# Cross attention with semantic bias: maxima by rows, unnormalised exponentials by columns, sums by a product with ones, keys and values made up front

### What is the reference?

```python
q, k_text, v_text = x @ Wq, text @ Wk, text @ Wv          # 256x320, 77x320, 77x320 per batch
ip_k, ip_v        = ip @ Wk_ip, ip @ Wv_ip                # 43x320 per batch
text_out = softmax(q_h @ k_h.T * scale) @ v_h             # per head, D = 16
text_probs = softmax(q @ k_text.T * scale)                # over all 320 channels
sem = (text_probs @ text) @ ip.T * scale                  # 256x43, shared by the heads
fused = q_h @ ip_k_h.T * scale + 0.5 * sem
ip_out = (softmax(fused) * spatial_mask[:, None]) @ ip_v_h
out = (text_out + ip_out) @ Wout + bout + x
```

### Which lines change?

The row form keeps the maxima alone (two bfloat16 parts, four rows of `qpack`). The column form takes exponentials that are not normalised; the sums come from a product of the same exponentials with a matrix of ones, laid out like the numerators, then Ln and Exp(-x) on ScalarE give the reciprocals and VectorE multiplies. The numerators go to DRAM and come back with the text and the ip half of each head on the same partitions, where GpSimd masks and adds them. Keys stay up front, but values and token products of all batches are now made in iteration 0, the values going through DRAM. Products that use half of the array's rows or columns (third chunk of queries and keys, third block of the text logits, the two halves of the projection, the semantic term of the columns) are placed in pairs on different halves. The Fori loop is unrolled. Iterations still overlap three pairs.

```diff
 def rows(...)                      # the same logits in row form, ten units of two banks
-    maxima -> m_neg; row_exps = SQ + m_neg; Exp; two sums; Ln; m_neg - ln; three bf16 parts
+    maxima -> m_neg; two bf16 parts   (TENSOR_REDUCE of text and of ip, out of SQ2)

-def columns(j, q, n):
-                for i in range(2):
-                    pe.matmul(ST[i][0:TOK, :]..., sel_t, sempack[q ^ 1][:, S * u:S * (u + 1)]...broadcast_to((P, 2, S)))
-                    for k in range(2):
-                        mm = pe.matmul(ST[i][0:TOK, S * k:S * (k + 1)], kpack[...], qpack[...])
+def columns(p, s):
+                for u in range(2):
+                    for j in range(2):
+                        pe.matmul(ST[u][0:TOK, S * j:S * (j + 1)], kpack[...], qpack[...])
+                for u in range(2):
+                    there, sel = (slice(64, TOK), sel_a) if u == 0 else (slice(0, N), sel_b)
+                    pe.matmul(ST[u][there, :]..., sel, sempack[p % 3][:, S * u:S * (u + 1)]...broadcast_to((P, 2, S)))

-def value_products(j, q, n):         # waits for masked; 4 products, 32 columns each
-                    mm = pe.matmul(NU[32 * i:32 * (i + 1), 0:S], v_sb[...][:, e, HG * c + i, :], pt[n % 2][:, i, :])
+def value_products(p, s):            # waits for exped
+                        mm = pe.matmul(NZ[32 * g:32 * (g + 1), at], ones[u], pt[s % 2][u][:, S * j:S * (j + 1)])
+    ...
+                        mm = pe.matmul(NU[32 * g:32 * (g + 1), at], v_sb[p % 2][u][:, 2 * D * h:2 * D * (h + 1)],
+                                       pt[s % 2][u][:, S * j:S * (j + 1)])

-def mask_probs(...): pt * mask on POOL (DVE for the last pair), 10 per pair
-def products_out(...): hs <- NU on ACT, 6 per pair
+def reciprocals(p, m):               # ACT, 5 per pair
+                act.activation(rec[n % 2], NZ[:, :], ACT.Ln).then_inc(ln_done, 1)
+                act.activation(rec[n % 2], rec[n % 2], ACT.Exp, scale=-1.0).then_inc(r_done, 1)
+def normalise(p, m):                 # DVE, 5 per pair
+                dve.tensor_tensor(nums[...], NU[:, :], rec[n % 2], ALU.mult).then_inc(nu_done, 1)
+def numerators_out(p, c):            # SP, 3 per pair: 512, 512, 256 KB
+                    sp.dma_start(hd01[2 * p + c].rearrange("k r q -> r k q"), nums[cc % 2])
+def numerators_in(p, c):
+                    sp.dma_start(both[cc % 2], hd01[2 * p + c].rearrange("k r (m q) -> (r m) k q", m=2))
+def hidden(p, c):                    # POOL, 3 per pair: both[:, 1] *= mask; hs = both[:, 0] + both[:, 1]

-def values(j, q, i, nxt):            # 3 per pair, 4 matmuls of 320 columns each
+def values(n):                       # 16 in all, in iteration 0; out on ACT, to DRAM, back by load_values

+def queries(p), queries_last(p):     # third slice of rows and third chunk on halves of the array
-                for c in range(CHUNKS):       # project: 3 matmuls of 128 rows for each of 4 tiles
-                    mm = pe.matmul(b[:, 0:C], hs[:, c, P * t:P * (t + 1)], wout_sb[:, c, :])
+                for kb in range(5):           # 5 pairs of matmuls of 64 rows for each of 2 pairs of tiles
+                    for u in range(2):
+                        mm = pe.matmul(PJ[u][:, 0:C], hs[half, kb, P * t:P * (t + 1)], wout_sb[half, kb, :])

+START = "Q K0 K1 K2 L G0 K3 T K4 S K5 K6 K7 K8".split()
+FILL = ["K9", "K10", "K11 G1", "G2 G3 V0", "V1 V2 V3", "V4 V5", "V6 V7 V8", "V9 V10", "V11 V12 V13", "V14 V15"]
```

More of the change, by code:

```diff
@@ L166, in xattn_kernel @@
         pT_sb = sb("pT_sb", [T, Q2], F32)
[L169 to L176, removed]
+        m_neg = sb("m_neg", [P, 2, TILES, H], F32)
+        m_parts = sb("m_parts", [P, TILES, 2, 2, H], BF16)
@@ L189, in xattn_kernel @@
[L189 to L194, removed]
+        NU, NZ = bank("NU"), bank("NZ")
+        d_xw = [sem(f"d_xw{k}") for k in range(3)]
@@ L220, in xattn_kernel @@
+        ST_OF = [8, 16, 20]
         block = ctx.enter_context(nc.Block())
         def need(eng, s, value):
[L224 to L255, removed]
+            if value > 0:
+                eng.wait_ge(s, value)
@@ new lines, in kinds, with parts_of_k, parts_of_q @@
+        def kinds(i):
+            return i < PAIRS, 0 <= i - 1 < PAIRS, 0 <= i - 2 < PAIRS, i + 1 < PAIRS
+        def parts_of_k(n):
+            g, c = divmod(n, 3)
+            if c < 2:
+                return [kp01[:, c, part, KT * g:KT * (g + 1)] for part in range(3)], KT
+            return [kp2[:, part, 2 * TOK * g:2 * TOK * (g + 1)] for part in range(3)], 2 * TOK
+        def parts_of_q(p, c):
+            if c < 2:
+                return [q01[:, c, part, :] for part in range(3)], Q2
+            return [q2[p % 2][:, part, :] for part in range(3)], S
@@ L257, in _, with unit @@
+        def unit(r):
+            u, r = divmod(r, 5)
+            if r < 4:
+                return u, 2 * u + r % 2, r // 2
+            return u, 2 * u, 2
         @block.sync
         def _(sp):
[L259 to L263, removed]
@@ L302, in _ @@
-            sp.dma_start(ctx_sb[1][:], ctxT[1]).then_inc(d_ctx, 16)
-            sp.wait_ge(s_low, 1)
-            sem_row(1)
-            sp.wait_ge(k_low, 3 * GROUPS)
-            def iteration(j, q, fin, old, cur, nxt):
-                more = nxt and (not isinstance(j, int) or j + 2 < PAIRS)
-                if fin:
-                    need(sp, o_done, TILES * (j - 1))
-                    sp.dma_start(out[j - 2], ob).then_inc(d_out, 16)
-                if old:
-                    sp.dma_start(xr_sb[:], xr[j - 1]).then_inc(d_xr, 16)
+            for k in range(3):
+                sp.dma_start(xT_sb[:, k, :], xT[0, :, k]).then_inc(d_xw[k], 16)
@@ new lines, in pack_queries @@
+            def pack_queries(p, c):
+                need(sp, q_low, 3 * p + c + 1)
+                for s in range(SLOTS):
+                    rows = slice(D * s, D * (s + 1))
+                    if c < 2:
+                        sp.dma_start(qpack[p % 2][rows, 8 * c:8 * c + 8, :],
+                                     q01[:, c, Q_PART[s], :]).then_inc(d_qp[c], 16)
+                    else:
+                        for e in range(2):
+                            sp.dma_start(qpack[p % 2][rows, 16:20, S * e:S * (e + 1)],
+                                         q2[p % 2][64 * e:64 * (e + 1), Q_PART[s], :]).then_inc(d_qp[c], 16)
@@ L342, in _ @@
-            run(sp, iteration)
+                    pack(i + 1, 2)
+                    semantic_row(i + 1)
+            for i in range(PAIRS + 2):
+                iteration(i)
             sp.wait_ge(d_out, 16 * PAIRS)
@@ L346, in _, with queries @@
         def _(pe):
+            def queries(p):
+                need(pe, d_xT, 16 * p)
+                need(pe, mT_done, 2 * (p - 1))
+                need(pe, pT_done, p)
+                need(pe, s_rest, p)
+                for c in range(2):
+                    for k in range(2):
+                        if p == 0 and c == 0:
+                            pe.wait_ge(d_xw[k], 32)
+                        pe.matmul(PJ[c], wq_sb[:, k, P * c:P * (c + 1)], xT_sb[:, k, :], start=(k == 0), stop=False)
+                if p == 0:
+                    pe.wait_ge(d_xw[2], 32)
+                for c in range(2):
+                    half = slice(64 * c, 64 * (c + 1))
+                    pe.matmul(PJ[c], wq_sb[half, 2, P * c:P * (c + 1)], xT_sb[half, 2, :],
+                              start=False, stop=True).then_inc(q_mm, 1)
@@ new lines, in queries_last @@
+            def queries_last(p):
+                need(pe, q_rs, 3 * p + 1)
+                for k in range(3):
+                    for u in range(2):
+                        half = slice(64 * u, 64 * (u + 1))
+                        rows = half if k == 2 else slice(0, P)
+                        mm = pe.matmul(PJ[0][half, 0:S], wq_sb[rows, k, 256:320], xT_sb[rows, k, S * u:S * (u + 1)],
+                                       start=(k == 0), stop=(k == 2), skip_group_check=True)
+                mm.then_inc(q_mm, 1)
@@ new lines, in keys @@
+                b = ST[n % 2]
+                if n == 0:
+                    pe.wait_ge(d_wk, 16)
+                if c < 2:
+                    ps = b[:, 0:KT].rearrange("p (b t) -> p b t", t=TOK2)
+                    cols = slice(P * c, P * (c + 1))
+                    for e in range(2):
+                        at = 0 if e == 0 else TOK + N
+                        for k in range(KC):
+                            text = ctx_t[:, k, 4 * T * g:4 * T * (g + 1)].rearrange("p (b e t) -> p b e t", e=2, t=T)[:, :, e, :]
+                            pe.matmul(ps[:, :, at:at + T], wk_sb[:, k, cols], text,
+                                      start=(k == 0), stop=(k == KC - 1), skip_group_check=True)
@@ new lines, in keys, with token_products @@
+                mm.then_inc(k_mm, 1)
+            def token_products(g):
+                need(pe, g_done, g - 1)
+                pe.wait_ge(d_ctx[g], 32)
+                b = (NU, NZ)[g % 2]
+                for j in range(4):
```

(164 more changed lines are left out.)

1172 lines of the change are left out of this document (535 added, 637 removed).

### What did one profiled run look like?

One profiled execution on the slowest core, in us unless ns is written; L12 is line 12 of the kernel. 1 busy time (PEld: TensorE's weight loads), 2 busy tenths in 40 slices (PEclk: granted clock), 3 DMA queues, 4 the chain that ended last, 5 costly groups with the idle time before them and its releaser, 6 DMA issues. The chain is left out here.

```text
span 534.3 us, 10342 instructions
## 1 busy us (share of the span) xinstructions
PE 457.2 (86%) x3440; PEld 282.7 (53%) x3440; DVE 368.0 (69%) x655; ACT 308.9 (58%) x977; POOL 256.1 (48%) x157
## 2 busy tenths in 40 slices
PE   4989976789989997899859986999899988875976
PEld 3658743544746563466436653556465745542534
DVE  0122379979988898489837987489668965896461
ACT  0333438558954894369715982479547953693350
POOL 6332320036775476347716493447744773375040
PEclk9999988899999999799979998899799978999898
DMA  8797204714273246304650358124731462110021
GB/s 320 237 205 166 93 5 98 153 45 147 64 144 90 101 104 139 103 7 153 123 147 21 124 98 163 59 96 103 128 119 61 125 105 58 57 64 9 1 98 50
DMA packets 48208, 55.91 MB, mean 105 GB/s; under 512 B 20990, under 2 KB 39774, under 8 KB 48142
## 3 DMA queue, kind: packets, MB, share of 16 engines
q1 hardware_dynamic: 48156, 55.23, 40.8%
HBM read 23.61 MB, written 5.24 MB: 54 GB/s over the span
## 5 line engine op out<-in xcount | busy, mean ns | idle before, releaser
L239 POOL TENSOR_TENSOR pt<-pt,mask_sb 120x1024 f32<-120x1024 f32 x70 | 165.1, 2361 | 98.5 <-ACT pt L626 98.5
L626 ACT ACTIVATE pt<-ST 120x512 f32<-120x512 f32 x160 | 89.9, 632 | 41.8 <-PE ST L498 41.6
L374 PE MATMUL PJ<-xT_sb,wq_sb 128*128 128x512 f32 (+1 forms) x144 | 73.3, 649 | 8.1 <-DMA xT_sb<-xT 8.1
L777 DVE TENSOR_TENSOR weights_exps<-SQ,m_neg 128x616 f32<-128x616 f32 (+1 forms) x128 | 78.2, 653 | 2.2
L641 ACT ACTIVATE weights_exps<-LG,m_neg 128x77 f32<-128x77 f32 (+1 forms) x256 | 75.7, 336 | 4.5 <-DVE m_neg L762 4.1
L632 ACT ACTIVATE weights_exps<-weights_exps 128x960 f32<-128x960 f32 x64 | 66.4, 1038 | 18.7 <-DVE weights_exps L777 18.5
L761 DVE TENSOR_REDUCE m_neg<-SQ 128x8 f32<-128x616 f32 x64 | 50.8, 794 | 29.1 <-PE SQ L451 26.5
L493 PE MATMUL ST<-sempack,cbs 128*120 128x512 bf16 x160 | 64.9, 406 | 5.7 <-DMA qpack<-mT_sb 5.7
L931 POOL TENSOR_TENSOR q_parts<-rest,q_parts 128x512 bf16<-128x512 f32 (+1 forms) x24 | 27.8, 1157 | 81.9 <-ACT q_parts L619 81.8
L498 PE MATMUL ST<-qpack,kpack 103*120 103x256 bf16 x320 | 64.1, 282 | 0.0
L514 PE MATMUL NU<-pt,v_sb 120*32 120x256 f32 x640 | 52.0, 397 | 11.9 <-POOL pt L239 8.7
(11 more groups left out here) (71 smaller groups left out, 682.3 us busy)
## 6 DMA issues: line engine op xcount, KB each, us to landing
qpack<-q_parts SPq DMA_DIRECT2D x96, 128.0 KB, 4.5
xT_sb<-xT SPq DMA_DIRECT2D x8, 768.0 KB, 6.6
kpack<-k_parts SPq DMA_DIRECT2D x96, 60.0 KB, 3.7
xr_sb<-xr SPq DMA_DIRECT2D x8, 640.0 KB, 5.2
out<-ctx_hs_ob SPq DMA_DIRECT2D x8, 640.0 KB, 3.2
ctx_hs_ob<-ctxT SPq DMA_DIRECT2D x4, 960.0 KB, 5.4
ctx_sb<-ctxT SPq DMA_DIRECT2D x8, 480.0 KB, 3.7
qpack<-q_parts SPq DMA_DIRECT2D x48, 64.0 KB, 2.5
```

Of the source, the lines that this page charges most:

```text
L239: eng.tensor_tensor(pt[n % 2][:, :, :], pt[n % 2][:, :, :], mask_sb[0:TOK, :].unsqueeze(1).broadcast_to((TOK, HG, S)), ALU.mult).then_inc( ...
L374: mm = pe.matmul(PJ[1][0:nr, :], wq_sb[:, k, P * c:P * c + nr], xT_sb[:, k, :], start=(k == 0), stop=(k == 2))
L626: act.activation(pt[n % 2][:, 2 * i:2 * i + 2, :].rearrange("p h q -> p (h q)"), ST[i][0:TOK, :], ACT.Exp).then_inc(exped, 1)
L777: done = dve.tensor_tensor(row_exps[r % 2][:, :, t0:t1], b[:, :, t0:t1], m_neg[:, kind, at].unsqueeze(2).broadcast_to((P, 2 * HG, t1 - t0) ...
```

### What were the times without the change?

| | before |
|---|---|
| time, median of 3 runs | 537.25 us |
| profiled execution, its own span | 534.3 us |
| TensorE (PE) busy | 457.2 us, 86% |
| VectorE (DVE) busy | 368.0 us, 69% |
| ScalarE (ACT) busy | 308.9 us, 58% |
| GpSimd (POOL) busy | 256.1 us, 48% |
| moved by DMA | 55.91 MB, queue q1 40.8% of 16 engines |

### What was expected?

TensorE was taken to bound the kernel. 537 us minus 35 of its work, minus 20 of waits, plus 8 of tail gave 490; the unrolled loop and better filled start brought it to 484, range 452 to 514.

### Faster or slower?

The kernel now needs 9.0% more time.

The changed kernel takes 586.66 us (median of 4 runs, 584.37 to 589.58) against 536.54 us for the kernel before in the same runs: a ratio of 1.090, 95% interval 1.084 to 1.095. It is slower by 9%. The profiled execution spans 586.1 us.

A forecast was written before the change was run, and what follows sets the result against it.

The forecast's parts named there:

- What the change takes off the other three is off the path.: VectorE, ScalarE and GpSimd: most of the subtractions, row exponentials, row sums and block masking removed would only remove waits.
- The sum of TensorE's work, minus 35 us.: TensorE over the run: savings on values, queries, column semantic product, projection and keys, against the added product with ones; together minus 35 us.
- values: TensorE's value products: 64 float32 products in place of 96, 61.0 us becoming about 41, minus 20.
- semantic product of the columns: On TensorE, run in pairs on different columns of the array: half of 64.9 us, minus 32.
- product with ones: On TensorE, an added product that doubles the value products: plus 52 us.
- queries: On TensorE, from 9 full products per pair to 6.5: minus 20 us.
- keys and projection together: On TensorE, the projection (10 slots for 12) and the third chunk of the keys: about minus 15 us.
- I count 20 us as real waits that go.: Of 77 us with no matmul recorded, 20 us are waits that go, part of them in 63 to 111 us.
- the very mechanism: In-order queue: three numerator trips each delaying packing 5 us, iteration 58 us or more, about 570 us; slower given 0.06.
- Iteration 54.2 to 45.: Each later iteration shortens from 54.2 to about 45 us, as values and token products of all pairs move into iteration 0.
- Start 125 us.: The start lengthens from 111 to about 125 us, with values and token products of all pairs in iteration 0.
- Tail, plus 8 us.: Last pair: reciprocal, multiplication, two DMA trips, mask and sum in series before its projection, about plus 8 on 43.8 us.

### Why was the prediction wrong?

The forecast was 484 us (452 to 514), with 0.90 for faster; measured were 586.7, outside the range and on the other side of the kernel before. Its sum took 35 us off TensorE's work and 20 us off its waits. In the profiles TensorE's busy time fell by 8 us and the rest of the span, in which it waits, grew by 60.

The main cause is the order of work in SyncE's single DMA queue, closed to a loop with TensorE. The change put three trips of the numerators to DRAM and back per pair into the queue that also packs the next pair's operands (the DMAs that gather queries and keys into `qpack` and `kpack`), and doubled the DMAs that pack the third chunk of heads (24 for 12, because its halves now lie on different partitions). Starting one takes SyncE 0.64 us. The last numerators of a pair stood behind them, and their write then took 9.3 us to land (median) where it took 4.3 to 4.5 in the runs that moved either kind of DMA away; the projection waited for those numerators, and the next packing waited for steps behind the projection: 63.8 us an iteration where there had been 54.2. Three runs show it. With the trips issued from GpSimd's queue, same bytes and same matmuls, the kernel took 548.4 us. With twelve of the 48 packing DMAs of a pair issued from ScalarE's queue it took 537.7 us. With the trips and those twelve left out it took 497.1 us.

The Trainium skill says in "DMA: Bandwidth & Descriptors", section "Anatomy of one DMA — SWDGE (gpsimd) path", that the DMA engines do not wait on semaphores and that any such wait happens on the issuing sequencer before dispatch. The trace of the changed kernel agrees, for SyncE's queue: the read back of the last numerators, issued at 329.39 us, is the first instruction after the write issued at 318.75, and nothing else was issued in the 10.6 us between, in which the write landed.

Point by point:

- **"What the change takes off the other three is off the path."** Nothing speaks against it: with 177 us off VectorE, 101 off ScalarE and 130 off GpSimd the kernel was slower. No run takes only their work off.
- **The sum of TensorE's work, minus 35 us.** Near in sum once the long stalls are out: with the trips and the twelve packing DMAs left out its busy time was 423.9 us, 33 less than the 457.2 before. In the changed kernel itself it was 448.8, only 8 less, with the same matmuls at a lower granted clock (mean 0.889 for 0.959). By group, in the changed kernel: values 61.0 to 37.5 us (forecast minus 20, measured minus 23.5); semantic product of the columns 64.9 to 34 (as forecast); product with ones 53.3 (forecast 52); queries 73.3 to 63.3 (forecast minus 20, measured minus 10); keys and projection together minus 9 (forecast minus 15). The projection got nothing in the changed kernel, 60.7 for 60.9 us, but 48.9 us in the run that took 497.1 us, where the granted clock was higher.
- **"I count 20 us as real waits that go."** This is the step that failed: in place of 20 us less there were 60 us more in which TensorE is not busy. Its two largest waits, 41.6 us before the projection and 33.2 before the fifth unit of the row form, are new. Waits were counted only as something the change removes. The forecast named the very mechanism (trips and packing in one in-order queue, 58 us an iteration or more, 570 us) and gave all of "slower" 0.06; the only figure it set beside it was the mean DMA share of 0.42. Such a share says nothing of the order: in the kernel after it is 0.55 in a middle iteration, and the loop closed all the same. What was not counted is the number of DMAs that SyncE starts for a pair, 48 of packing and 6 of trips where there had been 36 of packing, and where in this order each result is due.
- **Iteration 54.2 to 45.** The middle ones came to 62 to 66 us; with the trips and the twelve packing DMAs left out, to 47.0.
- **Start 125 us.** It was 115.2. Keys, values and token products of all pairs filled it well: TensorE was busy for 103.4 us of it.
- **Tail, plus 8 us.** It was plus 12: at the very end the projection waits 10.8 us for the last trip, in series with everything.

So what the change saves lay under two waits that replace each other: taken out together they leave 497.1 us, 40 less than the kernel before, though such a kernel does not compute the whole result. That the 33 us of TensorE's work make this gain is argued, not shown. The two moves to other queues, worth 38 and 49 us singly, gave no more together (540.8 us). Each brought a wait of its own: in GpSimd's program three trips run one after the other, and ScalarE computes nothing for 9.2 us while it starts its twelve. That these hold the 540.8 us is read from the traces, not tested. What stays open is how near to 497.1 us a kernel that computes everything could come; no placement without such costs was tried. The share of the bytes is not fully separated either: leaving the trips out gave 17 us more than moving them.

### What carries over to other kernels?

Before adding DMAs to an in-order queue, list what it issues in an iteration, times the cost of an issue (0.64 us here), and ask for each transfer which engine waits for it and what in the queue stands ahead of it; a mean DMA share answers none of that. Splitting a tile over halves of the array to save matmul time can double the issues needed to gather it, and that may cost more than the matmuls save: here twelve issues in the wrong place of the queue cost 49 us. When two waits lie in parallel loops, removing one shows only the distance to the other: take both out in one run, without handing the work to a third engine, before judging what the rest of a change is worth. When a product is left out to see what it costs, look at what its semaphore released: here that moved another engine's work as well.

### What did the runs show of the hardware?

Less work on TensorE did not mean less time. The product with ones, busy 50 to 53 us, was left out of three kernels: of the changed kernel (597.5 for 586.7 us), of the one with the trips and twelve packing DMAs moved to other queues (551.5 for 540.8), and of the one with both left out (507.1 for 497.1). Each time the mean granted clock of the profile fell, 0.889 to 0.856, 0.921 to 0.862 and 0.959 to 0.900, and busy time fell by 10 to 20 us only, so the matmuls that were left ran longer. That the clock made these kernels slower is not shown. Leaving the product out also let ScalarE's reciprocals start later, and in the last two settings TensorE's waits ahead of the value products grew from 3.2 to 14.1 us, as much as the kernels lost. And in the second setting 8.6 us of the difference lie in the first stretch (122.8 us at a clock of 0.94 for 114.2 at 1.00), where neither kernel makes this product.

The level of the clock shows in single groups. In the changed kernel 20 matmuls of the projection took 5.70 us right after a stall of 4.6 us, at a granted clock of 0.50, and 20 of the same shape took 2.96 us eight microseconds later, at 1.00: a ratio of 1.93, the step from 1.2 to 2.4 GHz. Right after the other stall, of 6.9 us before the fifth unit of the row form, the clock was at 0.50 for 4.3 us. The Trainium skill, "TensorE: Matmul & The Clock Gate", Part 1, gives 1.2 and 2.4 GHz as the two states of the clock gate; these figures agree. So these stalls were paid twice: once as a wait, and once as slower matmuls behind it, 2.7 us of them in this projection.
